# Counting (hyperedge, node) pairs: PSUM sums zeroed by ScalarE after each bucket in place of a running sum and its differences

## The chip, the cores and the metric

One Trainium2 chip, one core. The kernel runs as one launch. The metric is device time in microseconds (us), lower is better; the median of the runs of the kernel before is 8388.39 us.

## What is computed

The whole kernel is a graph network: a hypergraph attention layer over 106,250 edges between 6,250 nodes and 1,250 hyperedges, a layer norm, a graph convolution with a mixture of 64 experts behind it, and another norm. The change lies in the part that prepares the attention layer. Cut to what matters there:

```
alpha = leaky_relu(sum(concat(x_i, x_j) * att))        # for every edge (node, hyperedge), 8 heads
alpha = exp(alpha - segment_max(alpha, node))
alpha = alpha / (segment_sum(alpha, node) + EPS)
D = segment_sum(ones, node);  B = segment_sum(ones, edge)
```

The logit of an edge depends only on its node and its hyperedge. So the kernel does not go over single edges here: it counts how often each pair (node, hyperedge) occurs, and adds the logarithm of that count to the pair's logit. For each bucket of 128 nodes this is a table of 128 x 1251 counts (1,250 hyperedges and one column for all others). What a later stage reads from DRAM is minus the logarithm of the count, with a very large value (the mark) where the count is zero, and the sum of all counts over the buckets (`k.total`), and, for each node, its degree (`k.degrun`).

## The kernel before

The work runs in phases that follow one another. `phase_count` is the third. Before it, `phase_rank` has sorted the edges by source into tiles of 128 edges, each tile belonging to one of 49 buckets of nodes. There are 928 tiles with the padding.

In `phase_count` all five engines work side by side and are tied together by semaphores:

- VectorE (DVE) makes two one-hot tables for each tile: `onehot_node` (128 x 128, line 562) and `onehot_edge` (128 x 1251, line 563). It has room for four groups of four tiles, and waits on `s_used` before it writes a group again.
- TensorE (PE) multiplies the two, three matmuls for each tile (line 582), into `run`, three banks of PSUM that hold the counts. After each group of four tiles it waits for its own last matmul (line 585) before it hands the group back. Ahead of every second tile it waits on `s_go`.
- SyncE (SP) reads from a table which bucket the next two tiles belong to, waits on `s_evac` until the buckets ahead of it are out of PSUM, and adds to `s_go` (lines 514 to 519).
- ScalarE (ACT) waits at a bucket's end for its last matmul and copies `run` to `snap` (`snapshot`, line 602). The sums are never zeroed: `run` is a running sum over all buckets. ACT then takes the logarithm of the bucket's counts (line 609), makes the mark from it (`no_edge`, line 613), and stores the finished table (line 618).
- GpSimd (POOL) subtracts the last snapshot from this one, which gives the bucket's own counts (line 536), and later the logarithm from the mark (line 529). Between these it issues the indirect DMAs that scatter the edges sorted by target, seven for each bucket (line 108).

The last snapshot of the running sum is the sum over all buckets, and is stored as such (line 630). The degrees come out as a running sum too, and `phase_softmax` takes differences of them (line 781).

## Time and profile before

| | us |
|---|---|
| median of 3 runs (8385.6 to 8392.65) | 8388.39 |
| the profiled execution, its own time | 8388.24 |
| its span in the trace | 8386.6 |
| `phase_count`, first one-hot to last matmul | 1493 to 2364.5 |

How to read it: the profile shows one execution. Its span starts and ends within 2 us of the device time. An engine's busy time counts its instructions, not its waiting; a share of the whole span is a mean over twelve phases that are bound by different engines, so the stage has to be cut out first. TensorE's granted clock stands as a share of full speed: 1.00 is 2.4 GHz and 0.50 is 1.2 GHz.

### The profile page before, as it was taken

Reading aid. Unit: us, or ns where it says so; the run is one execution under the profiler, and the core shown is the slowest. Engines: PE = TensorE matmul, PEld = TensorE weight load, DVE = VectorE, ACT = ScalarE, POOL = GpSimd, SP = SyncE. Lnnn points to the kernel's source line nnn. Section 1 sums busy time; section 2 is a strip of 40 time slices with the busy share of each in tenths; the row PEclk is TensorE's granted clock in tenths of the full one; section 3 lists DMA queues with packets and bytes.
Section 4 is the critical chain, followed back from the end, with each engine's and each line's share of the span. In section 5 each row is a group of like instructions: output and inputs, shape, how many; then the busy total and the mean of one; then the engine's idle time right before and its main releaser. Section 6 shows DMA issues by size and latency. Waiting matters only on the chain. (4 is left out here: it accounts for less than half of the span.)

```text
span 8386.6 us, 96348 instructions
## 1 busy us (share of the span) xinstructions
PE 4008.3 (48%) x19182; PEld 2473.1 (29%) x19183; DVE 4035.2 (48%) x7542; ACT 2002.2 (24%) x3720; POOL 4428.6 (53%) x4044
## 2 busy tenths in 40 slices
PE   7611110566643333355555552355545570888820
PEld 2100000233210000144444442233333350666620
DVE  5200000899989999945555557322222242111127
ACT  0000000122269999711111110000000021222201
POOL 0277777677745555466666662576666504000042
PEclk6555555899976666567777776666666685999965
DMA  0000000011110000044444444533323402777731
GB/s 9 9 9 8 9 8 1 34 40 37 40 59 28 28 28 29 25 86 81 81 80 81 80 82 75 198 88 87 88 86 86 77 0 68 235 234 236 234 111 44
DMA packets 363033, 612.40 MB, mean 73 GB/s; under 512 B 101060, under 2 KB 233095, under 8 KB 362984
## 3 DMA queue, kind: packets, MB, share of 16 engines
q0 software_dynamic: 159408, 295.77, 16.2%
q1 hardware_dynamic: 196376, 284.10, 10.6%
q10 hardware_dynamic: 7200, 32.03, 1.0%
q14 instruction: 36, 0.29, 0.0%
q8 instruction: 13, 0.21, 0.0%
HBM read 506.74 MB, written 104.90 MB: 73 GB/s over the span
## 5 line engine op out<-in xcount | busy, mean ns | idle before, releaser
L955 POOL DMA_INDIRECT rowsS<-hyperedge_rows,idxS x928 | 995.2, 1072 | 606.0 <-issue 309.8
L108 POOL DMA_INDIRECT slots_by_target<-pay,target_slot x831 | 963.2, 1159 | 660.1 <-PE OE L877 428.7
L1286 POOL DMA_INDIRECT rows<-h_table,idx x928 | 960.6, 1035 | 598.0 <-DVE idx L1320 345.5
L108 POOL DMA_INDIRECT slots_by_source<-pay,source_slot x831 | 880.9, 1060 | 579.0 <-issue 579.0
L1304 PE MATMUL pm<-rows,ohT 128*128 128x257 f32 x1856 | 707.8, 541 | 854.4 <-issue 339.5
L1304 PEld LDWEIGHTS pm<-rows,ohT 128*128 128x128 f32 x1856 | 468.7, 270 | 1093.2 <-issue 1014.1
L877 PE MATMUL OE<-Pb,xs 128*32 128x512 f32 (+1 forms) x2352 | 411.4, 864 | 736.8 <-DVE xs L741 534.0
L582 PE MATMUL running<-onehot_edge,onehot_node 128*128 128x512 bf16 (+1 forms) x2784 | 595.9, 362 | 275.6 <-SPq L519 95.1
L1008 PE MATMUL pmS<-rowsS,ohS 128*128 128x256 f32 x1856 | 652.3, 515 | 11.2 <-DVE rowsS L1123 11.2
L722 DVE SCALAR_TENSOR_TENSOR Pb<-negative_b,ai,low 128x1251 f32<-128x1251 f32 x392 | 585.5, 1513 | 15.3 <-ACT low L808 15.3
L1337 DVE TENSOR_TENSOR big<-big,pm 128x257 f32 x464 | 196.2, 423 | 816.0 <-issue 609.9
L729 DVE CUSTOM_DVE_ANT_0 Pb<-Pb,log_counts_in 128x1251 f32<-128x1251 f32 x392 | 560.0, 1447 | 0.0
L562 DVE TENSOR_SCALAR onehot_node<-iota,edges 128x128 bf16<-128x128 f16 x928 | 527.9, 569 | 15.7 <-PEq L586 8.9
L1863 POOL DMA_DIRECT2D expert_outputs<-ye x161 | 87.0, 540 | 839.3 <-issue 447.2
L814 ACT ACTIVATE Pb<-Pb,ntop 128x1251 f32<-128x1251 f32 x392 | 523.6, 1336 | 11.2 <-DVE ntop L729 5.2
L808 ACT ACTIVATE low<-negative_b,ai 128x1251 f32<-128x1251 f32 x392 | 516.8, 1331 | 15.8 <-DVE Pb L722 5.1
L563 DVE TENSOR_SCALAR onehot_edge<-iota,edges 128x1251 bf16<-128x1251 f16 x928 | 515.6, 556 | 2.4 <-issue 2.4
L1008 PEld LDWEIGHTS pmS<-rowsS,ohS 128*128 128x128 f32 x1856 | 484.2, 274 | 99.9 <-issue 11.9
L433 PE MATMUL pX<-W,xT 128*128 128x256 f32 x236 | 120.7, 667 | 783.4 <-issue 773.2
L582 PEld LDWEIGHTS running<-onehot_edge,onehot_node 128*128 128x128 bf16 x2784 | 262.7, 102 | 609.1 <-issue 442.8
L1848 DVE COPY ye<-pY 128x256 f32<-128x256 f32 x161 | 68.3, 424 | 768.5 <-PE pY L1803 768.5
L995 PE MATMUL pU<-uq,ohTS 128*128 128x16 bf16 x2784 | 106.7, 172 | 658.4 <-ACT uq L1047 534.0
(298 smaller groups left out, 6495.9 us busy)
## 6 DMA issues: line engine op xcount, KB each, us to landing
w<-in_L_gnn_w_dram SPq DMA_DIRECT2D x322, 512.0 KB
negative_log_counts<-log_counts ACTq DMA_DIRECT2D x49, 625.5 KB
log_counts_in<-negative_log_counts SPq DMA_DIRECT2D x49, 625.5 KB
expert_inputs<-zeroE SPq DMA_DIRECT2D x23, 896.0 KB
xt<-expert_inputs SPq DMA_DIRECT2D x161, 128.0 KB
expert_outputs<-ye POOLq DMA_DIRECT2D x161, 128.0 KB, 4.4
rowsS<-hyperedge_rows,idxS POOLq DMA_INDIRECT x928
rows<-h_table,idx POOLq DMA_INDIRECT x928
```

The costliest lines, as they stand in the source:

```text
L108: self.pool.indirect_dma_start(self.table[:, :], bass.IndirectOffsetOnAxis(ap=self.slot[:, c:c + 1], axis=0), self.pay[:, c, :], None, bou ...
L562: dve.tensor_scalar(ohn[:, u, q, :], k.iota16[:, 0:P], e[:, 0:1], None, ALU.is_equal).then_inc(s_oh, 1)
L563: dve.tensor_scalar(ohe[:, u, q, :], k.iota16[:, :], e[:, 1:2], None, ALU.is_equal).then_inc(s_oh, 1)
L582: last = pe.matmul(run[:, c:c + w], ohn[:, u, q, :], ohe[:, u, q, c:c + w], start=False, stop=True, skip_group_check=True)
L722: dve.scalar_tensor_tensor(Pb[:, h, :], nb[:, h, :], ai[:, u, h:h + 1], low[:, h % HALF, :], ALU.subtract, ALU.min).then_inc(s_x, 1)
L729: dve.tensor_tensor_reduce(Pb[:, h, :], Pb[:, h, :], lc[:, u, :], 1.0, CEIL, ALU.add, ALU.min, ntop[:, u, h:h + 1]).then_inc(s_m, 1)
L808: act.activation(low[:, h % HALF, :], nb[:, h, :], ACT.Identity, bias=ai[:, u, HEADS + h:HEADS + h + 1], scale=0.2).then_inc(s_low, 1)
L814: act.activation(Pb[:, h, :], Pb[:, h, :], ACT.Exp, bias=ntop[:, u, h:h + 1], scale=-1.0, accum_out=asum[:, u, h:h + 1]).then_inc(s_e, 1)
L955: pool.indirect_dma_start(rows[:, u, q, :], None, k.OEB[:, :], bass.IndirectOffsetOnAxis(ap=idx[:, u, q:q + 1], axis=0), bounds_check=boun ...
L1008: last = pe.matmul(pm[:, (u % 2) * (Q // 2) + g, 0:FEAT], oh[:, u % B, q, :], rows[:, u % B, q, 0:FEAT], start=(q % 2 == 0), stop=(q % 2 = ...
L1286: pool.indirect_dma_start(rows[:, u, q, 0:FEAT], None, k.H[:, :], bass.IndirectOffsetOnAxis(ap=idx[:, u, q:q + 1], axis=0), bounds_check=b ...
L1304: last = pe.matmul(pm[:, (u % 2) * (Q // 2) + g, 0:FEAT + 1], oh[:, u, q, :], rows[:, u, q, :], start=(q % 2 == 0), stop=(q % 2 == 1))
```

## The change

`run` now holds one bucket at a time. After ACT has copied `run` to `snap`, it writes zeros over `run` (line 612 of the changed kernel) and only then lets the next bucket start. The two GpSimd subtractions are gone. ACT takes the logarithm straight from `snap`, makes the mark, negates the logarithm with a third instruction, and stores it. The mark is added to the stored table in DRAM by a DMA that accumulates (`join`), and so is each snapshot to `k.total`; both are issued by GpSimd. Each accumulating DMA into `k.total` waits until the one before it has landed, and `join` waits until the stored table has landed. `k.total` is filled with zeros at the start. The degrees need no differences any more.

```
--- before
+++ after
@@ phase_count: sync
+            sp.dma_start(k.total[:, :], zero[:, :]).then_inc(s_fill, 16)
@@ phase_count: gpsimd
-            def mask(b):
-                pool.wait_ge(s_ln, b * 2 + 2)
-                pool.tensor_tensor(lc[:, b % 2, :], none[:, b % 2, :], lc[:, b % 2, :], ALU.subtract).then_inc(s_neg, 1)
+            def join(b):
+                pool.wait_ge(s_ln, b * 2 + 2)
+                pool.wait_ge(s_LC[b % 2], 16 * (b // 2) + 16)
+                pool.dma_start(k.LC[b, :, :], none[:, b % 2, :], accum_op=ALU.add).then_inc(s_join[b % 2], 16)
+            pool.wait_ge(s_fill, 32)
             for b in range(NTILE):
                 u = b % 2
                 pool.wait_ge(s_snap, b + 1)
-                if b >= 2:
-                    pool.wait_ge(s_LC[u], 16 * (b // 2))
-                pool.tensor_tensor(lc[:, u, :], snap[:, u, :], snap[:, 1 - u, :], ALU.subtract).then_inc(s_diff, 1)
+                if b:
+                    pool.wait_ge(s_total[1 - u], 16 * ((b - 1) // 2) + 16)
+                pool.dma_start(k.total[:, :], snap[:, u, :], accum_op=ALU.add).then_inc(s_total[u], 16)
                 scatter.columns(b * PER, b * PER + PER // 2)
                 if b:
-                    mask(b - 1)
+                    join(b - 1)
                 scatter.columns(b * PER + PER // 2, (b + 1) * PER)
@@ phase_count: scalar
-            def snapshot(b, u):
+            def snapshot(b, u, joined):
                 ends = act.value_load(k.ends[0:1, bass.ds(b, 1)], min_val=1, max_val=NT)
                 act.wait_ge(s_mm, ends + 1)
-                if not isinstance(b, int) or b >= 1:
-                    act.wait_ge(s_diff, b)
+                if joined is not None:
+                    act.wait_ge(s_total[u], joined)
                 act.activation(snap[:, u, :], run[:, 0:HC], ACT.Copy, accum_out=k.degrun[:, bass.ds(b, 1)]).then_inc(s_snap, 1)
                 act.wait_ge(s_snap, b + 1)
-                act.sem_inc(s_evac, 1)
+                act.activation(run[:, 0:HC], zero[:, :], ACT.Copy).then_inc(s_evac, 1)
-            def logs(b, u):
-                act.wait_ge(s_diff, b + 1)
-                act.activation(lc[:, u, :], lc[:, u, :], ACT.Ln, bias=tiny[:, 0:1]).then_inc(s_ln, 1)
+            def logs(b, u, joined):
+                if joined is not None:
+                    act.wait_ge(s_LC[u], joined)
+                act.activation(lc[:, u, :], snap[:, u, :], ACT.Ln, bias=tiny[:, 0:1]).then_inc(s_ln, 1)
                 act.wait_ge(s_ln, b * 2 + 1)
+                if joined is not None:
+                    act.wait_ge(s_join[u], joined)
                 act.activation(none[:, u, :], lc[:, u, :], ACT.Relu, bias=tiny[:, 1:2], scale=-1e28).then_inc(s_ln, 1)
-            def store(b, u):
+                act.wait_ge(s_ln, b * 2 + 2)
+                act.activation(lc[:, u, :], lc[:, u, :], ACT.Copy, scale=-1.0).then_inc(s_neg, 1)
                 act.wait_ge(s_neg, b + 1)
                 act.dma_start(k.LC[bass.ds(b, 1), :, :].rearrange("a p n -> (a p) n"), lc[:, u, :]).then_inc(s_LC[u], 16)
             with act.Fori(1, NTILE // 2) as i:
                 for u in range(2):
                     b = i * 2 + u
-                    store(b - 2, u)
-                    snapshot(b, u)
-                    logs(b - 1, 1 - u)
+                    snapshot(b, u, i * 16)
+                    logs(b, u, i * 16)
@@ phase_softmax: vector
-            o(dve.tensor_copy(k.deg[:, 0:1], k.degrun[:, 0:1]))
-            o(dve.tensor_tensor(k.deg[:, 1:], k.degrun[:, 1:], k.degrun[:, 0:NTILE - 1], ALU.subtract))
+            o(dve.tensor_copy(k.deg[:, :], k.degrun[:, :]))
```

On ACT, one bucket of the loop stood like this before (the names are the tiles; `snap` is the snapshot, `running` the sums in PSUM, and what stands behind "waits" are semaphores):

```order
L602 REGISTER_ALU [waits counted,bucket_counts_ready]
L602 ACTIVATE snap,running_degree<-running 128x1251
L603 REGISTER_ALU
L609 ACTIVATE log_counts<-log_counts,tiny 128x1251 [waits count_copied,bucket_counts_ready]
L610 ISA
L613 ACTIVATE no_edge<-log_counts,tiny 128x1251 [waits log_counts_ready]
L618 ISA [waits negative_log_counts_ready]
L618 DMA negative_log_counts<-log_counts 128x1251
```

And so in the changed kernel, on ACT at the same place:

```order
L607 REGISTER_ALU [waits counted]
L609 REGISTER_ALU [waits totals_joined0]
L609 ACTIVATE snap,running_degree<-running 128x1251
L610 REGISTER_ALU
L612 ACTIVATE running<-zero_counts 128x1251 [waits count_copied]
L619 ACTIVATE log_counts<-snap,tiny 128x1251 [waits log_counts_stored0]
L620 ISA
L625 ACTIVATE no_edge<-log_counts,tiny 128x1251 [waits log_counts_ready,no_edge_joined0]
L626 REGISTER_ALU
L628 ACTIVATE log_counts<-log_counts 128x1251 [waits log_counts_ready]
L631 ISA [waits negative_logs_ready]
L631 DMA negative_log_counts<-log_counts 128x1251
```

Two ACTIVATE instructions are new in a bucket, L612 and L628. L612 stands between the snapshot and the release of the next bucket, and the waits on POOL's results have become waits on DMAs of the bucket two before.

On POOL, one bucket before:

```order
L536 TENSOR_TENSOR log_counts<-snap 128x1251 [waits log_counts_stored0,count_copied]
L108 DMA slots_by_target<-pay,target_slot 118784x2 x3
L529 TENSOR_TENSOR log_counts<-no_edge,log_counts 128x1251 [waits log_counts_ready]
L108 DMA slots_by_target<-pay,target_slot 118784x2 x4
L536 TENSOR_TENSOR log_counts<-snap 128x1251 [waits log_counts_stored1,count_copied]
```

On POOL in the changed kernel, at the same place:

```order
L540 DMA total_counts<-snap 128x1251 [waits totals_joined1,count_copied]
L108 DMA slots_by_target<-pay,target_slot 118784x2 x3
L532 DMA negative_log_counts<-no_edge 128x1251 [waits log_counts_stored1,log_counts_ready]
L108 DMA slots_by_target<-pay,target_slot 118784x2 x4
L540 DMA total_counts<-snap 128x1251 [waits totals_joined0,count_copied]
```

Each of the two subtractions has become the issue of an accumulating DMA at the same place among the scatters.

## Rows read from the trace of the kernel before

**Rows 1.** The page: busy tenths in 40 equal slices, and the granted clock.

```profile
DVE  5200000899989999945555557322222242111127
PEclk6555555899976666567777776666666685999965
```

**Rows 2.** Busy time by stretch of `phase_count`: stretch, length, engines (instructions), granted clock, DMA.

```profile
1520.50:2324.50 804.00, 552.20 (x2586) 243.43 (x2586) 795.07 (x1708) 189.73 (x191) 622.57 (x431) 0.93 0.11 38
2324.50:2364.50 40.00, 30.66 (x144) 13.86 (x144) 36.03 (x88) 6.66 (x6) 16.16 (x10) 0.91 0.12 48
```

**Rows 3.** Waits of PE, 1520.5 to 2324.5: total us, times, longest.

```profile
PE running L582 <- SPq L519: 88.1, 76, 3.1
PE running L582 <- DVE onehot_node L562: 66.4, 76, 4.2
PE running L582 <- DVE onehot_edge L563: 64.0, 68, 2.6
PE running L582 <- PE running L582: 11.2, 19, 0.9
```

**Rows 4.** Groups by line and shape, same stretch: busy us, mean ns, idle before.

```profile
L562 DVE TENSOR_SCALAR onehot_node<-iota,edges 128x128 bf16<-128x128 f16 x854 | 500.5, 586 | 8.9 <-PEq L586 8.9
L563 DVE TENSOR_SCALAR onehot_edge<-iota,edges 128x1251 bf16<-128x1251 f16 x854 | 475.8, 557 | 0.0
L582 PE MATMUL running<-onehot_edge,onehot_node 128*128 128x227 bf16 x862 | 237.0, 275 | 0.0
L536 POOL TENSOR_TENSOR log_counts<-snap 128x1251 f32<-128x1251 f32 x48 | 135.5, 2823 | 134.0 <-ACT snap L602 132.5 <-issue 1.3
L529 POOL TENSOR_TENSOR log_counts<-no_edge,log_counts 128x1251 f32<-128x1251 f32 x47 | 133.8, 2847 | 0.6
```

**Rows 5.** In order of time, DVE and POOL around a subtraction: start, duration.

```profile
1811.42 3.30 DVE L562 TENSOR_SCALAR onehot_node<-iota,edges 128x128 bf16<-128x128 f16 x1
1811.81 2.85 POOL L529 TENSOR_TENSOR log_counts<-no_edge,log_counts 128x1251 f32<-128x1251 f32 x1
...
1816.33 0.26 DVE L562 TENSOR_SCALAR onehot_node<-iota,edges 128x128 bf16<-128x128 f16 x1
...
1816.96 0.41 DVE L562 TENSOR_SCALAR onehot_node<-iota,edges 128x128 bf16<-128x128 f16 x1
```

**Rows 6.** In order of time, PE at a bucket's end: start, duration, idle before.

```profile
1954.30 1.23 PE L582 MATMUL running<-onehot_edge,onehot_node 128*128 128x512 bf16 x6 [0.55 <-DVE onehot_node L562]
1957.27 1.23 PE L582 MATMUL running<-onehot_edge,onehot_node 128*128 128x512 bf16 x6 [1.74 <-issue]
1959.00 2.31 PE L582 MATMUL running<-onehot_edge,onehot_node 128*128 128x512 bf16 x12 [0.51 <-SPq L519]
1961.81 2.31 PE L582 MATMUL running<-onehot_edge,onehot_node 128*128 128x512 bf16 x12 [0.51 <-DVE onehot_node L562]
```

**Rows 7.** In order of time, ACT at the same bucket's end.

```profile
1955.74 1.21 ACT L602 ACTIVATE snap<-running 128x1251 f32<-128x1251 f32 x1 [10.33 <-PE running L582]
1956.85 0.20 ACT L602 ACTIVATION_READ_ACCUMULATOR snap<-running  x1
1957.24 1.34 ACT L609 ACTIVATE log_counts<-log_counts,tiny 128x1251 f32<-128x1251 f32 x1 [0.20 <-issue]
```

**Rows 8.** In order of time, PE: bursts that follow longer idle stretches.

```profile
1536.10 4.33 PE L582 MATMUL running<-onehot_edge,onehot_node 128*128 128x512 bf16 x12 [4.24 <-DVE onehot_node L562]
...
1573.83 2.30 PE L582 MATMUL running<-onehot_edge,onehot_node 128*128 128x512 bf16 x12 [2.41 <-DVE onehot_edge L563]
...
1605.66 3.63 PE L582 MATMUL running<-onehot_edge,onehot_node 128*128 128x512 bf16 x12 [2.28 <-DVE onehot_node L562]
...
1933.74 1.92 PE L582 MATMUL running<-onehot_edge,onehot_node 128*128 128x512 bf16 x6 [2.03 <-DVE onehot_node L562]
1936.57 4.33 PE L582 MATMUL running<-onehot_edge,onehot_node 128*128 128x512 bf16 x12 [0.90 <-DVE onehot_edge L563]
...
2007.90 3.13 PE L582 MATMUL running<-onehot_edge,onehot_node 128*128 128x512 bf16 x12 [2.97 <-SPq L519]
```

**Rows 9.** GpSimd's direct DMAs of 128 x 256 f32 (another phase): issue and landing.

```profile
L1863 POOL DMA_DIRECT2D expert_outputs<-ye x161: 539/539/609, 7143.1 to 8034.8; - x161
...
DMA to landing us min/median/max: 2.0/4.4/6.0
```

**Rows 10.** One store of a finished table, us by us: the last two columns are DMA share and GB/s.

```profile
1815.00:1816.00 1.00, 0.68 (x3) 0.23 (x3) 1.00 (x5) 0.00 (x0) 1.00 (x1) 1.00 0.30 125
1816.00:1817.00 1.00, 0.10 (x2) 0.11 (x2) 1.00 (x5) 0.00 (x0) 0.70 (x2) 1.00 1.03 425
1817.00:1818.00 1.00, 1.00 (x7) 0.51 (x7) 1.00 (x5) 0.00 (x0) 0.69 (x2) 1.00 0.30 92
```

More of the change, by code:

```diff
@@ L486, in phase_count @@
         tiny = sb("tiny", [P, 2], F32)
+        zero = sb("zero_counts", [P, HC], F32)
         fill = sb("fillD", [P, NT, 2], F32)
@@ L532, in _ @@
                 pool.wait_ge(s_snap, b + 1)
[L533 to L536 removed]
+                if b:
+                    pool.wait_ge(s_total[1 - u], 16 * ((b - 1) // 2) + 16)
+                pool.dma_start(k.total[:, :], snap[:, u, :], accum_op=ALU.add).then_inc(s_total[u], 16)
                 scatter.columns(b * PER, b * PER + PER // 2)
                 if b:
[L539 removed]
+                    join(b - 1)
                 scatter.columns(b * PER + PER // 2, (b + 1) * PER)
[L541 removed]
+            join(NTILE - 1)
             scatter.finish()
+            pool.wait_ge(s_total[(NTILE - 1) % 2], 16 * ((NTILE - 1) // 2) + 16)
+            for u in range(2):
+                pool.wait_ge(s_join[u], 16 * ((NTILE + 1 - u) // 2))
         @block.vector
         def _(dve):
[L546 removed]
+            dve.memset(zero[:, :], 0.0).then_inc(s_z, 1)
             dve.memset(fill[:, :, 0:1], -1.0).then_inc(s_z, 1)
@@ L618, in store @@
                 act.dma_start(k.LC[bass.ds(b, 1), :, :].rearrange("a p n -> (a p) n"), lc[:, u, :]).then_inc(s_LC[u], 16)
-            snapshot(0, 0)
-            snapshot(1, 1)
-            logs(0, 0)
+            for b in range(2):
+                snapshot(b, b, None)
+                logs(b, b, None)
             with act.Fori(1, NTILE // 2) as i:
@@ L624, in _ @@
                     b = i * 2 + u
-                    store(b - 2, u)
-                    snapshot(b, u)
-                    logs(b - 1, 1 - u)
-            store(NTILE - 3, 0)
-            snapshot(NTILE - 1, 0)
-            act.dma_start(k.total[:, :], snap[:, 0, :]).then_inc(s_tot, 16)
-            logs(NTILE - 2, 1)
-            store(NTILE - 2, 1)
-            logs(NTILE - 1, 0)
-            store(NTILE - 1, 0)
-            act.wait_ge(s_tot, stored)
-            act.wait_ge(s_LC[0], 16 * (NTILE // 2 + 1))
-            act.wait_ge(s_LC[1], 16 * (NTILE // 2))
+                    snapshot(b, u, i * 16)
+                    logs(b, u, i * 16)
+            snapshot(NTILE - 1, 0, 16 * (NTILE // 2))
+            logs(NTILE - 1, 0, 16 * (NTILE // 2))
 def phase_softmax(nc, k):
```

13 lines of the change are left out of this document (6 added, 7 removed).

## The prediction, made before the changed kernel had run

> **What bounds the kernel now.** The page's slices come first: DVE is at 8 or 9 tenths in the slices of `phase_count` and at 4 to 5 in most later ones [rows 1]. So the stage is cut out and read alone. Between the first and the last snapshot lie 804 us and 48 buckets, 16.75 us each; DVE is busy for 795 of them, PE for 552 [rows 2]. PE still waits: 130.4 us for the one-hots, 88.1 us for SP's release at the buckets' ends, 11.2 us for itself [rows 3]. DVE waits for almost nothing (8.9 us) [rows 4]. So DVE bounds the stage.
>
> Why DVE is busy is in the means. A one-hot of 128 columns takes 586 ns on average, more than one of 1251 columns [rows 4]. The timeline tells why: where nothing disturbs it, a new tile starts after 0.63 us (1816.33 to 1816.96), but the one-hot that meets GpSimd's subtraction takes 3.30 us, and ends when the 2.85 us on GpSimd end [rows 5]. Two subtractions of 2.8 us stand in each bucket [rows 4], so they hold DVE for about 5.2 us of the 16.75. That is the cover under which everything else hides today.
>
> Once DVE is free, PE is next. A bucket has 18 tiles (862 third matmuls in 48 buckets [rows 4], a few records missing), so DVE would need 18 x 0.63 = 11.4 us. PE at full clock starts four tiles every 2.81 us (1959.00 to 1961.81: 2.31 of matmuls, 0.51 until it has seen its own last one) [rows 6], so 4.5 x 2.81 = 12.65 us, and a gap at the bucket's end comes on top. The new bound is PE and the hand-over, not DVE.
>
> **The subtractions go.** DVE gets its 5.2 us a bucket back and falls to 11.4 us. Beyond the point where PE bounds, at 12.65 us and the gap, this is worth nothing. DVE can be up to sixteen tiles ahead, so it fills during the gap and is not waited for after it.
>
> **The hand-over grows by a zeroing.** Today PE is idle for 1.74 us at a bucket's end [rows 6]: the snapshot starts 0.21 us after the last matmul, and PE runs again 1.53 us after that start (1955.74 to 1957.27) [rows 6, 7]. In the changed kernel the zeroing takes the place of the logarithm, which starts 1.50 us after the snapshot does. No zeroing into PSUM stands in this trace. Its bounds are the snapshot, 1.21 us, and the logarithm, 1.34 us, both 1251 columns [rows 7]; I take 1.34, since it reads SBUF as the logarithm does. From the end of the snapshot's last part (1957.05) to PE's start are 0.22 us, which I keep. So PE starts 1.50 + 1.34 + 0.22 = 3.06 us after the snapshot, and the gap is 0.21 + 3.06 = 3.27 us.
>
> With 18 tiles a bucket, every second bucket ends in the middle of a group of four, where the gap adds 3.27 and splitting a burst 0.15 (two of 1.23 for one of 2.31 [rows 6]); every other one ends with a group and swallows its 0.51. Mean: 3.09 us. The period at full clock is 12.65 + 3.09 = 15.74 us, 1.01 less than now, and over 48 buckets 48 us would be saved.
>
> **TensorE's clock.** This term decides. The stage has a granted clock of 0.93 on average now [rows 2], so part of it already runs at 1.2 GHz. Which part, the bursts show: after 4.24 us of idle time twelve matmuls take 4.33 us instead of 2.31; after 2.97 us 3.13; after 2.28 us 3.63; after 2.41 us nothing is lost; and after 2.03 us six take 1.92 instead of 1.23, and the twelve behind them 4.33 [rows 8]. The losses are 2.02, 0.82, 1.32, 0.00 and 2.71 us. Today most gaps are 0.5 or 1.74 us and DVE's stalls of about 2.2 us hide what they cost. In the changed kernel every bucket holds a gap of 3.27 us, nearest to the rows of 2.97 and 4.24, and what the clock costs lies on the path. Bounds: nothing, if the clock holds, and 2.71 us. I take the mean of the four that lost time, 1.72 us a bucket. The period becomes 17.46 us, 0.71 more than now: 48 x 0.71 = +34 us.
>
> The Trainium skill bears on this (TensorE: Matmul & The Clock Gate, "HAM oscillation — how this bites in real kernels"): a kernel whose bursts are short against the waits between them goes cold and pays half clock again at every burst, not once. By that rule each of the 48 gaps is paid for, as in the sum; by the rows alone it could be fewer, since one gap of 2.41 us cost nothing.
>
> **ACT's other new work.** The negation adds one instruction of at most 1.34 us [rows 7]. ACT is idle for over 10 us before a snapshot [rows 7] and after the change has zeroing, logarithm, mark and negation, 1.50 + 4 x 1.46 = 7.3 us from the snapshot's start, in a period of 17. It costs nothing; without that cover it would be 1.46 us a bucket.
>
> **The accumulating DMAs.** Two for each bucket, of 625 KB. GpSimd's issue: the nearest row is 0.54 us for a direct DMA of 128 rows [rows 9], against 2.8 us of arithmetic that goes, so POOL has more room than before. Landing is the unknown. Below stands 2.0 us, the shortest landing of a small direct DMA [rows 9]; a plain store of a table keeps the DMA engines for some 2 us [rows 10]. Above, an accumulate reads its target as well as writing it: three times the longest landing, 3 x 6.0 = 18 us. I take 3 x 4.4 = 13 us at the most likely upper end and probably under 10. What queues behind it: POOL waits for the total of the bucket before, issued one period (17 us) ago; ACT's snapshot waits for the total of two buckets ago; its mark waits for the join of two buckets ago, issued about 6 us after a snapshot and wanted 4 us after the next, some 15 us later. Under 15 us of landing nothing waits. Cost: 0.
>
> **The ends.** After the last snapshot PE has 48 tiles of padding (144 matmuls) and takes 40.0 us now [rows 2]. Without the subtractions it needs 3.06 + 12 x 2.81 = 36.8 us: -3. The tail of ACT and POOL (last store, last join) fits into these 37 us: 7.3 + 6.0 + 13 = 26. Zeroing `k.total` at the start is one more DMA, waited for only by POOL: 0. The dropped difference in `phase_softmax` is well under 1 us: 0. Other phases are untouched.
>
> **Sum.** -48 (period at full clock) + 82 (clock, 48 x 1.72) - 3 (end) = +31 us. The profiled execution took 8388.24 us, the median is 8388.39, so both give the same base: about 8419 us.
>
> **Rivals.**
> - *The clock holds, and it is faster.* This ends on the other side. If the gap costs up to 0.6 us of clock a bucket, the time is 8388 - 51 = 8337 to 8366 us. For it speaks that 2.41 us cost nothing and that PE gets denser between the gaps (0.82 of the time in matmuls). Against it, that all three idle stretches nearest to 3.3 us or above lost something. It turns at a clock cost of 1.07 us a bucket (51 / 48). Chance 0.2.
> - *The gain and the clock cancel.* A cost of 0.7 to 1.4 us a bucket gives 8371 to 8405, no change that can be told. The 0.82 us after 2.97 us of idle time stands for it. Chance 0.2.
> - *The accumulates land late.* If one takes over 17 us, each bucket lasts as long as the landing, since each total waits for the last: at 20 us, 48 x (20.5 - 16.75) = +180, 8568 us. For it: two such DMAs, seven scatters and a store share the rings. Against it: the stage uses 0.11 of the DMA engines [rows 2]. Chance 0.08.
> - *A little of both*, joins late by 1 to 3 us in some buckets on top of the clock: 8440 to 8520. Chance 0.07.
>
> The Trainium skill has a price for the landing (DMA: Bandwidth & Descriptors, "Anatomy of one DMA — SWDGE (gpsimd) path"): about 2 us and the bytes at 436 GB/s. For 640,512 bytes that is an estimate of 3.5 us for a plain copy, and the waits would all stay hidden, as in the sum. No run here shows an accumulate yet.
>
> **How the numbers follow.** The forecast itself, a clock cost of 1.4 to 2.7 us a bucket, 8405 to 8467, has 0.45 and is the likeliest; its own range is 8405 to 8455. What a measurement of this kernel can tell from no change is about 0.2%, 17 us. Slower: 0.45 + 0.08 + 0.07 = 0.6; same 0.2; faster 0.2. For eight in ten the range reaches over the second case, most of the first rival and part of the fourth: 8348 to 8480.
>
> **What would show each step.** DVE's mean for `onehot_node` falls from 586 ns to about 260 and its busy share well under 0.99; PE waits hardly at all for the one-hots. The gap at a bucket's end is about 3.3 us. `running<-zero_counts` takes 1.2 to 1.35 us. The granted clock in the stage falls from 0.93 to about 0.8. The snapshots stand 17.5 us apart. POOL never waits long for `totals_joined`. I am wrong if the granted clock stays at 0.9 with gaps of 3.3 us (then faster), or if ACT or POOL wait for DMAs at the buckets' ends (then far slower).

## The result, and the profile of the changed kernel

The changed kernel is slower: 8462.98 us (7 runs, 8449.19 to 8471.12) against 8384.33 for the kernel before (8 runs, 8380.57 to 8392.65), ratio 1.0091, 95% interval [1.0079, 1.0102]. The forecast was 31 us slower, the measurement 79. The sign holds; the size is off by 48 us, and the time lies near the upper end of the range.

The page of the changed kernel, busy tenths in the same 40 slices:

```profile
DVE  5200000666679999955555556422222242111127
PEclk6555555888876666667777776566666685999965
```

Against [rows 1], DVE falls from 8 and 9 tenths to 6 and 7 in the count stage. The stretch between the first and the last snapshot, and the one behind it, as in [rows 2] (length; PE, PEld, DVE, ACT, POOL busy; granted clock, DMA share, GB/s):

```profile
1520.40:2397.30 876.90, 585.69 (x2586) 258.31 (x2586) 560.91 (x1723) 306.89 (x290) 446.44 (x431) 0.88 0.54 105
2397.30:2436.40 39.10, 29.00 (x144) 13.66 (x144) 23.15 (x72) 6.33 (x6) 10.53 (x10) 0.96 0.37 66
```

The 48 buckets take 18.27 us each, 16.75 before: 73 us more. DVE was busy for 795 us and is now for 561, PE for 552 and now 586, and PE is idle for 291 us, where it was for 252. The rest of the kernel is within 4 us. The waits of the same stretch, as in [rows 3] (total us, times, longest):

```profile
PE running L589 <- SPq L521: 110.3, 70, 3.1
PE running L589 <- DVE onehot_edge L570: 95.2, 63, 3.0
PE running L589 <- PE running L589: 45.2, 66, 1.9
PE running L589 <- DVE onehot_node L569: 33.2, 32, 2.5
DVE onehot_node L569 <- PEq L593: 277.8, 171, 5.9
POOL total_counts L540 <- ACT snap L609: 369.4, 48, 45.6
POOL slots_by_target L108 <- DMA total_counts<-snap: 7.9, 26, 0.3
```

DVE, which waited for almost nothing, now waits 278 us for PE. So where the view puts a wait of PE down to DVE, PE waited for several semaphores, and DVE's was not the one that was late: the one-hots of every tile ahead of which PE was idle had been finished at least 8.5 us before. GpSimd waits for its accumulating DMAs 7.9 us in all, never over 0.3. The groups by line, as in [rows 4] (busy us, mean ns, idle before):

```profile
L569 DVE TENSOR_SCALAR onehot_node<-iota,edges 128x128 bf16<-128x128 f16 x861 | 239.6, 278 | 316.0 <-PEq L593 277.8 <-issue 36.7
L589 PE MATMUL running<-onehot_edge,onehot_node 128*128 128x227 bf16 x862 | 246.7, 286 | 0.0
L612 ACT ACTIVATE running<-zero_counts 128x1251 f32<-128x1251 f32 x48 | 58.4, 1217 | 5.6
L540 POOL DMA_DIRECT2D total_counts<-snap x48 | 51.8, 1079 | 369.4 <-ACT snap L609 369.4
```

One bucket in order of time (start, duration, idle before), PE, then ACT, then GpSimd, to be laid beside [rows 6] and [rows 7]:

```profile
1902.71 2.31 PE L589 MATMUL running<-onehot_edge,onehot_node 128*128 128x512 bf16 x12 [0.53 <-DVE onehot_edge L570]
1908.04 3.87 PE L589 MATMUL running<-onehot_edge,onehot_node 128*128 128x512 bf16 x12 [3.02 <-DVE onehot_edge L570]
1912.78 2.30 PE L589 MATMUL running<-onehot_edge,onehot_node 128*128 128x512 bf16 x12 [0.87 <-DVE onehot_node L569]
1915.59 2.31 PE L589 MATMUL running<-onehot_edge,onehot_node 128*128 128x512 bf16 x12 [0.50 <-issue]
1919.71 2.31 PE L589 MATMUL running<-onehot_edge,onehot_node 128*128 128x512 bf16 x12 [1.82 <-SPq L521]
```

```profile
1905.22 1.21 ACT L609 ACTIVATE snap<-running 128x1251 f32<-128x1251 f32 x1 [10.81 <-PE running L589]
1906.64 1.22 ACT L612 ACTIVATE running<-zero_counts 128x1251 f32<-128x1251 f32 x1
1907.80 1.32 ACT L619 ACTIVATE log_counts<-snap,tiny 128x1251 f32<-128x1251 f32 x1
```

```profile
1906.83 1.28 POOL L540 DMA_DIRECT2D total_counts<-snap  x1 [6.02 <-ACT snap L609]
1908.41 1.04 POOL L108 DMA_INDIRECT slots_by_target<-pay,target_slot  x1 [0.30 <-issue]
...
1912.02 1.10 POOL L532 DMA_DIRECT2D negative_log_counts<-no_edge  x1
1913.43 1.13 POOL L108 DMA_INDIRECT slots_by_target<-pay,target_slot  x1 [0.31 <-DMA total_counts<-snap]
...
1917.44 0.97 POOL L108 DMA_INDIRECT slots_by_target<-pay,target_slot  x1 [0.30 <-issue]
```

The hand-over is as forecast: 3.02 us of idle, the zeroing 1.22 us in it, then twelve matmuls in 3.87 us instead of 2.31. The 0.87 us behind those twelve is the turn of PE's loop: the program goes back to the loop's start after every fourth group of four tiles, and there PE is idle for 0.87 to 0.92 us, in the kernel before too. What the forecast does not have stands last: PE's group ends at 1917.90, while GpSimd issues the last of four scatters, and the next one starts 1.82 us later, not 0.50.

### The profile page after: what moved, and what is told of

It is laid out like the page before. It is cut to its first block and busy times, and to the rows that moved or that the text cites. A ratio compares the mean times of both kernels' runs of the same rounds, so it can differ in the third digit from the quotient of the medians.

```text
span 8454.8 us, 96589 instructions
## 1 busy us (share of the span) xinstructions
PE 4043.1 (48%) x19182; PEld 2490.5 (29%) x19183; DVE 3789.8 (45%) x7541; ACT 2119.9 (25%) x3818; POOL 4244.3 (50%) x4044
## 5 line engine op out<-in xcount | busy, mean ns | idle before, releaser
L1309 PE MATMUL pm<-rows,ohT 128*128 128x257 f32 x1856 | 726.3, 553 | 830.4 <-issue 319.0
L589 PE MATMUL running<-onehot_edge,onehot_node 128*128 128x512 bf16 (+1 forms) x2784 | 629.0, 380 | 316.0 <-SPq L521 117.1
L882 PEld LDWEIGHTS OE<-Pb,xs 128*32 128x32 f32 x2352 | 109.3, 161 | 1040.6 <-issue 1040.6
```

What stands on the lines that cost most here:

```text
L589: last = pe.matmul(run[:, c:c + w], ohn[:, u, q, :], ohe[:, u, q, c:c + w], start=False, stop=True, skip_group_check=True)
L882: last = pe.matmul(OE[CH * j:CH * j + CH, g, c:c + w], xs[:, h, :], Pb[:, h, c:c + w], start=False, stop=True, skip_group_check=True)
L1309: last = pe.matmul(pm[:, (u % 2) * (Q // 2) + g, 0:FEAT + 1], oh[:, u, q, :], rows[:, u, q, :], start=(q % 2 == 0), stop=(q % 2 == 1))
```

## The account that the experiments are read by

For each kernel the rows of PE's timeline between the first and the last snapshot (49 snapshots, 48 periods) were added up: busy time, idle stretches that hold a snapshot (the hand-over), and all others. *Late* is the time from the modelled end of a group's last matmul to PE's next step, its own wait for that matmul, less 0.04 us (what it is when nothing disturbs it), over the 216 groups. All in us a bucket. The hand-over counts all 49 stretches whole, so a row's parts add up to 0.03 to 0.09 more than its period. The runs stood on several chips, on which the kernel before itself took between 8347 and 8396 us; so the ratios to it on the same chip are what compares.

| kernel | ratio | period | PE busy | hand-over | other idle | of it and the hand-over, late |
|---|---|---|---|---|---|---|
| before | 1 | 16.75 | 11.51 | 1.92 | 3.35 | 0.25 |
| changed | 1.0091 | 18.27 | 12.20 | 3.11 | 3.02 | 0.57 |
| e1 no accumulates | 1.0192 | 20.17 | 13.04 | 3.06 | 4.13 | 1.64 |
| e2 no join | 1.0199 | 19.87 | 13.08 | 3.11 | 3.74 | 0.72 |
| e3 no zeroing | 0.9939 | 15.93 | 11.11 | 1.80 | 3.06 | 0.39 |
| e4 join only | 0.9942 | 15.77 | 11.16 | 2.00 | 2.65 | 0.31 |
| e5 changed, again | 1.0087 | 18.31 | 12.31 | 3.11 | 2.95 | 0.46 |
| e6 late scatters | 1.0218 | 17.77 | 12.12 | 3.11 | 2.59 | 0.00 |
| e7 same, no accumulates | 1.0202 | 17.43 | 12.05 | 3.06 | 2.39 | 0.00 |
| e8 zeroed twice | 1.0170 | 19.69 | 12.64 | 4.47 | 2.67 | 0.25 |
| e9 scatters after store, no accumulates | 1.0189 | 20.23 | 12.90 | 4.18 | 3.21 | 1.57 |
| e10 scatters after store | 1.0099 | 18.27 | 12.28 | 3.50 | 2.54 | 0.32 |
| e11 more on SyncE | 1.0090 | 18.52 | 12.30 | 3.18 | 3.11 | 0.46 |
| e12 join only, again | 0.9950 | 15.96 | 11.30 | 1.96 | 2.74 | 0.39 |
| e13 spaced, no accumulates | 1.0028 | 17.44 | 12.02 | 3.06 | 2.42 | 0.01 |
| e14 changed, spaced | 1.0041 | 17.48 | 11.97 | 3.11 | 2.46 | 0.01 |
| e15 join only, spaced | 1.0029 | 16.98 | 11.69 | 2.91 | 2.41 | 0.00 |
| e16 before, unbroken | 1.0232 | 21.08 | 13.07 | 2.20 | 5.85 | 3.54 |

(e6 and e7 move work into a later phase, so their ratio and their period answer different questions.)

## First experiments: one part of the change at a time

**e1 and e2.** e1 has neither accumulating DMA and none of the waits on them; it leaves the mark out of the logarithms and the totals at zero. e2 keeps the one into the totals and leaves out the mark.

```diff
 def join(b):
     pool.wait_ge(s_ln, b * 2 + 2)
     pool.wait_ge(s_LC[b % 2], 16 * (b // 2) + 16)
-    pool.dma_start(k.LC[b, :, :], none[:, b % 2, :], accum_op=ALU.add).then_inc(s_join[b % 2], 16)
...
-    pool.dma_start(k.total[:, :], snap[:, u, :], accum_op=ALU.add).then_inc(s_total[u], 16)   # e1 only
...
```

> The changed kernel without both accumulating DMAs, and without the waits on them; this leaves the marks of empty pairs out of the tables and leaves the totals at zero. Measured so far: 8384 us before, 8463 us changed. Theory 1 (the longer hand-over with the zeroing and TensorE's lower clock behind it make the whole loss; the accumulating DMAs are hidden): no change from 8463, within 10 us. Theory 2 (the accumulating DMAs stretch TensorE's idle time between groups of four tiles, which is 3.02 us a bucket in the changed kernel and 2.0 by the count of groups): 30 to 47 us come back, 8416 to 8433 us, and the idle gaps of 1.1 to 2.5 us between groups are gone.

> The changed kernel without the accumulating DMA that adds the mark (the marks of empty pairs are left out of the tables); the accumulates into the totals stay. Theory 1: 8463 us, as the changed kernel. Theory 2: the long gaps stand about 12 us after a snapshot, when this DMA is in flight, so most of the 30 to 47 us come back with it alone: about 8430 us.

e1: 8517.48 us (8502.26 to 8518.89), ratio 1.0192 [1.0175, 1.0209]; e2: 8516.59 (8507.99 to 8521.87), 1.0199 [1.0182, 1.0216]. Taking work away made the kernel slower than the changed one, by 1%, which no theory had expected. The DMA share of the stage falls to 0.09 in e1 and 0.30 in e2, from 0.54, and that bought nothing: the accumulates' traffic is not what costs.

**e3 and e4.** e3 leaves the zeroing out (its counts run on from bucket to bucket). e4 is the kernel before with ScalarE's negation and the accumulating join, and nothing else of the change; it joins the mark of a bucket one bucket later, and it computes the whole reference.

```diff
-                act.activation(run[:, 0:HC], zero[:, :], ACT.Copy).then_inc(s_evac, 1)
+                act.sem_inc(s_evac, 1)
```

```diff
 # e4, from the kernel before
-                pool.tensor_tensor(lc[:, b % 2, :], none[:, b % 2, :], lc[:, b % 2, :], ALU.subtract).then_inc(s_neg, 1)
+                pool.wait_ge(s_LC[b % 2], 16 * (b // 2) + 16)
+                pool.dma_start(k.LC[b, :, :], none[:, b % 2, :], accum_op=ALU.add).then_inc(s_join[b % 2], 16)
...
-                if b:
-                    mask(b - 1)
+                if b >= 2:
+                    mask(b - 2)
...
+                act.activation(lc[:, u, :], lc[:, u, :], ACT.Copy, scale=-1.0).then_inc(s_neg, 1)
...
```

> The changed kernel with the zeroing left out and the next bucket released right after the snapshot, so the counts stay a running sum over the buckets and are wrong. Theory 1 (zeroing costs 1.3 us of hand-over and about 1.4 us of lost clock in each bucket): the gap is 1.74 us again, the granted clock of the stage is back above 0.92, and 48 x 2.7 = 130 us come back: 8320 to 8345 us, well below the kernel before. Theory 2 (only the 1.3 us themselves are the zeroing's; the clock falls for other reasons): 48 x 1.3 = 62 us come back, about 8400 us.

> The kernel before with one part of the change alone: the mark is joined by ScalarE's negation and an accumulating DMA, so one of GpSimd's two subtractions goes; the running sum, the difference on GpSimd and the early release stay, nothing is zeroed. Theory 1 (vector engine freed by 2.8 us a bucket, TensorE next at 12.65 + 1.56 of gap + under 1 of clock, about 15 us a bucket against 16.75): 48 x 1.8 = 85 us faster than before, about 8300 us (8280 to 8325). Theory 2 (the accumulating DMA stretches TensorE's gaps by 0.6 us or more in each bucket): about 8330 to 8345 us. If arithmetic on GpSimd were not what holds the vector engine: no change, 8384.

e3: 8301.5 us (8299.95 to 8310.42), ratio 0.9939 [0.9922, 0.9955]. The zeroing's 1.22 us cost 2.34 us a bucket: 1.31 in the hand-over and 1.09 in PE's busy time, its clock. On the first chip the ratio would be 8333 us, inside what Theory 1 gave. e4: 8301.2 (8293.36 to 8311.56), ratio 0.9942 [0.9925, 0.9959]: a version that beats both kernels. It takes one of GpSimd's two subtractions off DVE and puts nothing on the hand-over. The gain is smaller than it looks beside the text above, which is in us of the first chip: there the ratio would be 8336 us, outside Theory 1's 8280 to 8325 and inside Theory 2's range, and a bucket takes 15.77 us, not 15. The accumulate is not shown to be the reason: 0.31 us of it are late completions, and 0.36 is the turn of PE's loop. e3 has lost both subtractions and is no faster than e4, so the second one's going bought nothing that can be told.

## Second: where the scatters stand

**e5 to e8.** The changed kernel itself, as a control; all target scatters moved out of the stage into the softmax phase, with the accumulates (e6) and without (e7, mark and totals left out); and the zeroing done twice (e8).

```diff
-PER = 7
-HALVES = 5
+PER = 0
+HALVES = 9
```

```diff
+                act.activation(run[:, 0:HC], zero[:, :], ACT.Copy).then_inc(s_once, 1)
+                act.wait_ge(s_once, b + 1)
                 act.activation(run[:, 0:HC], zero[:, :], ACT.Copy).then_inc(s_evac, 1)
```

> The changed kernel itself, on the chip of this comparison, since the four kernels before it ran on another chip than its first run did. Both theories: a ratio to the kernel before of about 1.009 (1.008 to 1.010), and a period of 18.3 us a bucket.

> The changed kernel with GpSimd's scatters of the counting stage (343 of 831) moved into the softmax stage, nine instead of five for each half bucket. The counting stage is to be read from the trace (period 18.27 us a bucket in the changed kernel, 3.02 us of it idle between groups of four). Theory A (the gaps between groups over the 2.0 us of the count are the accumulating DMAs', or belong to the loops themselves): the period stays at 18.0 us or above. Theory B (SyncE's and TensorE's sequencers run slowly while GpSimd issues scatters: in the trace without accumulates SyncE's instructions, 0.03 to 0.3 us each elsewhere, take 0.7 us each for 7 us of every bucket, beside the scatters): no such stretch, the gaps between groups fall to about 2.3 us, the period to 17.3 to 17.6 us. The time of the whole depends on what nine scatters do to the softmax stage, of 1156 us.

> The changed kernel without the scatters in the counting stage and without both accumulating DMAs (this leaves out the marks of empty pairs and the totals): the hand-over with the zeroing alone, nothing on GpSimd. Theory B: period 17.3 to 17.5 us, as with late scatters alone. Theory A with the DMAs as the cause: only here the period falls, to 17.5. If it stays above 18, neither scatters nor accumulates stretch the gaps.

> The changed kernel with the zeroing done twice, one after the other: the gap at a bucket's end grows by 1.2 to 1.4 us to 4.5 us. If the gap's own length were all, 48 x 1.4 = +67 us over the changed kernel. If every microsecond of gap is also paid in clock, as between no zeroing and one (8301 to about 8430 on that chip, 2.7 us a bucket), more: +80 to +130 us. If the clock is already lost at every bucket, +55 to +70 us.

e5: 8466.25 us (8455.77 to 8475.14), 1.0087 [1.0070, 1.0104]. e6: 8574.65 (8572.55 to 8579.22), 1.0218 [1.0201, 1.0235]; e7: 8565.65 (8550.51 to 8570.06), 1.0202 [1.0185, 1.0219]; both are slower as wholes, since the scatters lengthen the later phase by some 135 to 145 us, but their count stage is what they were made for: 17.77 and 17.43 us a bucket. With nothing on GpSimd (e7) the stage runs within 0.03 us of the forecast 17.46. e6 stands between the two theories (17.3 to 17.6, or 18.0 and above). So the missed time belongs to GpSimd's DMA issues in the stage, the scatters above all; the accumulates are worth 0.34 us a bucket there, and 0.04 in the pair e14 and e13 below. No completion is late in either. e8: 8532.25 (8531.41 to 8541.48), 1.0170 [1.0153, 1.0187]: the second zeroing adds 1.36 us to the hand-over and 0.33 to PE's busy time, so 66 us for 48 instructions of 1.22 us, as forecast for a clock that is already lost at every bucket.

## Third: SyncE as the cause, refuted

In the changed kernel and e1, SyncE's instructions (it releases PE pair by pair) take up to 0.7 us each, the reads of its table up to 1.4 us in e1, in a stretch of about 7 us beside the scatters. My theory was that SyncE starves PE there. e9 moves e1's scatters behind the bucket's store; e10 does so with the accumulates kept; e11 gives SyncE one more instruction a pair.

```diff
                 # e9, e10; e9 without the accumulating DMAs
-                scatter.columns(b * PER, b * PER + PER // 2)
-                if b:
-                    join(b - 1)
-                scatter.columns(b * PER + PER // 2, (b + 1) * PER)
-            join(NTILE - 1)
+                join(b)
+                scatter.columns(b * PER, (b + 1) * PER)
```

```diff
+                    sp.sem_inc(s_spare, 1)    # e11
                     sp.sem_inc(s_go, 1)
```

> The kernel of e1 (no accumulating DMAs) with the target scatters of each bucket all issued after GpSimd has seen that bucket's log counts stored, some 8 to 10 us after the snapshot, where in e1 the first of them follow the snapshot directly. The same instructions, the same packets, another place. Theory B (SyncE, which releases the pairs of edges tiles to TensorE, steps slowly beside GpSimd's DMA issues, and it starves TensorE most where it has no lead yet, right after a snapshot): SyncE has gathered some 3 us of lead when the scatters come, the gaps between groups of four fall from e1's 4.13 us a bucket to about 2.5 and the time from 1.019 of the kernel before to 1.000 to 1.008. Rival: the load of the scatters costs the same wherever they stand in the bucket: 1.017 to 1.021.

> The changed kernel with both accumulating DMAs kept, but the join of a bucket's own logarithms awaited first and all the bucket's target scatters after it (about 9 to 17 us after the snapshot). Theory B: the column totals' accumulate alone stands in the first 8 us, SyncE keeps its lead, the gaps between groups fall from 2.95 to about 2.4 us a bucket, and the time from 1.009 to 1.000 to 1.006 of the kernel before. Rival (placement is of no account, or the late scatters push the next bucket's accumulate back): 1.007 to 1.015.

> The changed kernel with one more semaphore increment on SyncE for each pair of edge tiles, on a semaphore that nobody waits for. Where SyncE steps at its ordinary rate it costs well under 0.1 us a pair and TensorE never sees it, since SyncE's pair takes 0.9 us and TensorE's 1.4. Theory B: in the slow stretches it costs 0.7 us a pair, for the 3 or 4 pairs that fall into one, so the gaps between groups grow by 1 to 2.5 us a bucket and the time to 1.015 to 1.023 of the kernel before. Rival (SyncE's slow steps only accompany TensorE's gaps, which something else makes, as TensorE's own sequencer): within 0.1% of the changed kernel, 1.008 to 1.010.

> The kernel of e4 once more, in more rounds and beside other kernels: the kernel before, its column totals and running difference on GpSimd, no zeroing, and only the mark joined to the logarithms by ScalarE's negation and an accumulating DMA. Theory B and the account of the change (the zeroing gives back more than the difference freed) both say 0.9942 of the kernel before again, within 0.992 to 0.996. Rival: e4's gain belonged to that chip: 0.998 to 1.002.

e9: 8506.95 us (8502.41 to 8511.31), 1.0189 [1.0174, 1.0205]. e10: 8426.95 (8421.32 to 8436.77), 1.0099 [1.0084, 1.0115]. e11: 8423.79 (8417.06 to 8427.24), 1.0090 [1.0074, 1.0105]. All three contradict the theory as the cause of the loss. In e9 SyncE's slow instructions (0.4 us or more over the median of their kind) add up to 22 us in the stage, where e1 has 155, and the kernel is no faster; in e11 SyncE has more to do and nothing changes. e12 repeats e4: 8303.48 (8301.87 to 8314.68, 5 runs), 0.9950 [0.9937, 0.9964].

e9's trace shows what it is. PE, ACT and GpSimd in order of time:

```profile
1932.91 2.31 PE L578 MATMUL running<-onehot_edge,onehot_node 128*128 128x512 bf16 x12 [0.51 <-issue]
1941.42 4.11 PE L578 MATMUL running<-onehot_edge,onehot_node 128*128 128x512 bf16 x11 [6.21 <-SPq L521]
```

```profile
1938.60 1.21 ACT L596 ACTIVATE snap<-running 128x1251 f32<-128x1251 f32 x1 [14.21 <-remote]
```

```profile
1928.41 1.06 POOL L108 DMA_INDIRECT slots_by_target<-pay,target_slot  x1 [12.26 <-DMA negative_log_counts<-log_counts]
...
1936.17 0.97 POOL L108 DMA_INDIRECT slots_by_target<-pay,target_slot  x1 [0.30 <-issue]
```

The bucket's last matmul ends at 1935.22. ACT waits for that alone, and elsewhere starts its snapshot 0.21 us later; here it starts 3.38 us later, and PE itself takes its next step at 1938.46. Two engines see one completion 3.2 us late; the matmul ends beside the sixth of seven scatters in an unbroken row. The trace also records when the semaphore that tells of a finished matmul is updated, and here that is at 1938.43. So the update itself comes late, and the two engines then react at once. Sorted by the place in the row of GpSimd's issue beside which a group ends, the delay is 0.00 for the first four in e1 (40 groups) and 0.9 to 1.7 us on average for the fifth to seventh (55 groups, longest 3.7 us), and never over 0.5 us where GpSimd issues nothing. It is not that DMAs pile up: in e9 and e16 the last packet of the seventh scatter of a row starts 0.73 us behind the end of its issue (median), as that of the second does.

The kernel before has such a row too, and only one. For the first bucket there is no mask to make, so the seven scatters run on:

```profile
1524.99 1.22 POOL L108 DMA_INDIRECT slots_by_target<-pay,target_slot  x1 [0.16 <-issue]
...
1532.95 0.98 POOL L108 DMA_INDIRECT slots_by_target<-pay,target_slot  x1 [0.31 <-issue]
```

Beside them stands the 4.24 us of idle time before 1536.10 [rows 8]: the matmul ended at 1531.86, and its completion was 3.4 us late, the latest of that trace. So are the latest of e3 (4.7 us), e4 (4.6) and e12 (3.3), each beside a row of seven in the first two buckets. The view puts the 4.24 us down to DVE. Shorter rows are not free either: beside the fourth scatter of a row a completion is 0.4 us late on average in the kernel before (16 groups, longest 1.5) and 0.84 in the changed kernel (22 groups, longest 1.6).

e10 does not fit so well. Its seven scatters stand in a row as well, behind the accumulate into the totals, and yet *late* falls to 0.32 us a bucket. Beside the fifth to seventh the delay is 0.5 us on average in e10 (18 groups) and 0.6 in e2 (50 groups), which has that accumulate too; without any it is 1.4 in e1 and 2.3 in e9 (25 groups). Why is open.

## Fourth: breaking the row, and making one

e13 is e1, e14 the changed kernel, e15 is e4, each with GpSimd waiting for the landing of its scatters after the third and the fifth. e16 is the kernel before with one call moved. In the expectations, Theory C is that a row of four or more scatters with nothing between them makes completions late.

```diff
+    def pause(self):
+        g = (self.n - 1) // STEP % 2
+        self.pool.wait_ge(self.done[g], self.landed[g])
...
-                scatter.columns(b * PER, b * PER + PER // 2)
+                scatter.columns(b * PER, b * PER + 3)
+                scatter.pause()
                 if b:
                     join(b - 1)
-                scatter.columns(b * PER + PER // 2, (b + 1) * PER)
+                scatter.columns(b * PER + 3, b * PER + 5)
+                scatter.pause()
+                scatter.columns(b * PER + 5, (b + 1) * PER)
...
```

```diff
 # e16, from the kernel before
-                scatter.columns(b * PER, b * PER + PER // 2)
                 if b:
                     mask(b - 1)
-                scatter.columns(b * PER + PER // 2, (b + 1) * PER)
+                scatter.columns(b * PER, (b + 1) * PER)
```

> The kernel of e1 (no accumulating DMAs, 1.019 of the kernel before) with the seven scatters of a bucket issued as three, two and two, and GpSimd waiting between for the landing of those issued. Theory C, formed after e9 and e11: the semaphore that tells of a finished matmul arrives late, by up to 3.7 us, only after four or more scatters in an unbroken row, and e1 is slower than the changed kernel because nothing breaks the seven. Then the late arrivals are gone, the period falls from 20.17 to 17.4 to 18.0 us, and the time to 1.002 to 1.008. Rival: the delay belongs to the number of scatters issued, or to where they stand, not to the unbroken row: 1.016 to 1.021.

> The changed kernel, accumulating DMAs and all, with the scatters in rows of three, two and two with a wait for landing between them. Theory C: its late arrivals (0.57 us a bucket, worth 27 us, and the clock lost by them) go, period 18.27 to about 17.6, time 1.003 to 1.007. Rival: what is left of the missed 48 us is the accumulating DMAs' own and stays: 1.008 to 1.010.

> The kernel of e4 (0.994 to 0.995 of the kernel before) with the same spacing of the scatters. Theory C: about 0.3 us a bucket of late arrivals go and a little clock with them, 0.991 to 0.994. Rival: its late arrivals are too few to matter, or GpSimd, which now waits as well as subtracts, runs late for the next bucket: 0.994 to 1.000.

> The kernel before with one line moved: GpSimd's second subtraction of a bucket (the mark) stands ahead of the seven scatters and not between the third and the fourth, so that they make an unbroken row of seven. Same instructions. Theory C: late arrivals as in e1, 1 to 1.5 us a bucket, 1.006 to 1.016 of the kernel before. Rival (unbroken rows are of no account): 0.998 to 1.002.

e13: 8422.09 us (8407.02 to 8427.42), ratio 1.0028 [1.0018, 1.0037], from 1.0192. e14: 8428.45 (8421.51 to 8434.98), 1.0041 [1.0027, 1.0055], from 1.0091. e16: 8596.74 (8583.07 to 8604.37), 1.0232 [1.0214, 1.0251], more than the 1.006 to 1.016 expected: *late* is 3.54 us a bucket where 1 to 1.5 was. e16 also starts its scatters later in the bucket; but of the 4.33 us that its period is longer, 3.29 are late completions and 1.56 PE's busy time, and the rest is shorter than before. SyncE's slow instructions add up to 57 us there and to 218 in the changed kernel. e13's same instructions with two waits more are 1.6% faster than e1, and the kernel before, with one call moved, is 2.3% slower. PE's waits in the stage, e1, then e13, then e16:

```profile
PE running L581 <- SPq L521: 198.6, 81, 4.1
PE running L581 <- PE running L581: 47.8, 75, 1.9
PE running L581 <- remote: 45.5, 20, 4.2
```

```profile
PE running L588 <- SPq L525: 164.1, 81, 3.0
PE running L588 <- PE running L588: 38.2, 72, 0.9
...
PE running L588 <- remote: 0.9, 1, 0.9
```

```profile
PE running L581 <- remote: 145.0, 34, 5.4
PE running L581 <- SPq L519: 83.1, 58, 5.4
```

*remote* is the profile's word where it finds no releaser in time: 20 such waits in e1, one in e13, 34 in e16. One group of e16 beside GpSimd:

```profile
1896.83 2.31 PE L581 MATMUL running<-onehot_edge,onehot_node 128*128 128x512 bf16 x12 [0.90 <-DVE onehot_edge L562]
1904.23 4.33 PE L581 MATMUL running<-onehot_edge,onehot_node 128*128 128x512 bf16 x12 [5.10 <-remote]
```

```profile
1895.08 0.98 POOL L108 DMA_INDIRECT slots_by_target<-pay,target_slot  x1 [0.30 <-issue]
...
1901.47 0.97 POOL L108 DMA_INDIRECT slots_by_target<-pay,target_slot  x1 [0.30 <-issue]
```

And in e14, PE around a pause, where the groups follow after 0.51 us again (the 0.92 is the turn of the loop):

```profile
1913.30 3.77 PE L596 MATMUL running<-onehot_edge,onehot_node 128*128 128x512 bf16 x12 [0.92 <-SPq L525]
1917.57 2.31 PE L596 MATMUL running<-onehot_edge,onehot_node 128*128 128x512 bf16 x12 [0.51 <-PE running L596]
1920.39 2.31 PE L596 MATMUL running<-onehot_edge,onehot_node 128*128 128x512 bf16 x12 [0.50 <-SPq L525]
```

e15: 8417.05 us (8412.60 to 8428.62), 1.0029 [1.0017, 1.0040], slower than e4 and outside both ranges. Its late completions are gone (0.31 to 0.00), but GpSimd also subtracts there and is now late itself:

```profile
ACT no_edge L626 <- DMA negative_log_counts<-no_edge: 374.0, 46, 10.8
...
ACT snap L614 <- POOL log_counts L542: 103.6, 34, 3.8
```

The mark waits for the landing of a join that is issued late, and the snapshot, which had waited for PE, waits 34 times for the subtraction. A pause is free only while GpSimd has time to spare.

## Why the prediction was wrong

- **DVE is freed: right.** The mean of `onehot_node` fell from 586 to 278 ns, DVE's share of the stretch from 0.99 to 0.64, and it waits 278 us for PE. The 130.4 us that PE was said to wait for the one-hots were read too simply: by tiles, the one-hot had just been finished (less than 0.3 us before) in 26 of PE's 262 idle stretches, 40 us in all. In the changed kernel the same two rows still say 128.4 us, and none of it is DVE's.
- **The hand-over: right, a little high.** 3.02 to 3.09 us measured against 3.27; the zeroing takes 1.217 us, the lower of its bounds, where I had taken 1.34.
- **The clock's price: right.** PE is busy 12.20 us a bucket; 18 tiles at full clock are 4.5 x 2.31 = 10.40. The difference is 1.80 against 1.72 forecast. Some luck is in it: without the late completions it is 1.57 (e14), and the 1.72 was the mean of four rows from 0.82 to 2.71. The rule cited there (the Trainium skill, TensorE: Matmul & The Clock Gate, "HAM oscillation — how this bites in real kernels", short bursts between waits pay again at each) agrees with the trace: each of the 48 buckets lost over 1 us of it, where in the kernel before 27 lost over 0.5 and in e3, without the zeroing, 14 did; e3's mean is 0.71. The granted clock fell to 0.88, not to about 0.8: 1.80 us lost are 3.6 us at half clock in a period of 18.27, which by itself makes 0.90.
- **ACT's negation: right.** ACT still waits 10.81 us before a snapshot.
- **Landing of the accumulates: right that nothing waits.** The total's DMA, issued at 1906.83, had landed by 1913.43, so within 6.6 us; the longest wait for one was 0.3 us. In e15, where ACT waits for the join, it can go on 6.0 to 7.0 us after the join's issue began (44 waits, median 6.2). That is under the 13 us taken as the upper end. The estimate of 3.5 us from the Trainium skill (DMA: Bandwidth & Descriptors, "Anatomy of one DMA — SWDGE (gpsimd) path") was for a plain copy; for the accumulate the measured 6.2 decides.
- **The period at full clock: wrong, and this is the step that failed.** I took "PE at full clock starts four tiles every 2.81 us", with 0.51 us of idle time for each group, from rows in which nothing disturbed it. In every second bucket the hand-over swallows one of these 4.5 idles, so 4.0 stand outside it, 2.04 us a bucket; measured are 3.02. Two terms are missing. The larger is 0.57 us of completions seen late behind GpSimd's unbroken scatters: in e14, where only these are gone, the 3.02 are 2.46. The other is the turn of PE's loop: 47 of the 191 idles outside the hand-over take at least 0.87 us, 0.36 us a bucket more. It was there before and could have been read off: the 0.90 us before 1936.57 is one [rows 8]. The hand-over gives 0.16 back. In the kernel before, GpSimd's subtractions broke the seven scatters into three and four. The change put one short DMA issue in that place, and I had booked GpSimd's freed time as room without asking what its scatters do when they run on. *Late* was 0.25 us a bucket before and is 0.57 now.
- **The end: −3 forecast, −0.9 measured** (40.0 to 39.1 us). Small.

The account: the period came out at 18.27, not 17.46, 0.81 x 48 = 39 us. The end adds 2. The other phases gave back 4 in the profiled execution, and the profiled pair differs by 68 us where the medians differ by 79, which is 11 more. Together 48. Spacing the scatters recovers (18.27 - 17.48) x 48 = 38: 0.56 a bucket of idle, and 0.23 of clock that these idles had cost. That this is nearly all of the 39 is chance: the turn of the loop (+0.36) is set off by the hand-over (-0.16) and by a clock term that alone would have been 1.57, not 1.72 (-0.15). *A little of both* names a time that holds the measured one, but its mechanism, joins that land late, did not occur. The 8405 to 8467 of the forecast's own case holds it too, but by a clock cost of up to 2.7 us a bucket, and that was 1.80.

Removing the accumulates made it worse for the same reason: in the changed kernel the join stands between the third and the fourth scatter, in e1 nothing does. e13 shows it: it differs from e1 only in the two waits.

**What stays open.** That unbroken indirect DMA issues make completions arrive late is shown both ways (e13, e14, e16); how, is not. The semaphore's own update is what comes late: for the late groups it is recorded 2.0 us (e1, 39 groups) and 3.8 us (e16, 51 groups) behind the matmul's modelled end, in the median, for the others 0.014, and PE steps 0.03 us behind it. But the profile models the ends of matmuls, so a matmul that ended late and an update that was sent late look alike. Why an accumulate ahead of the row makes the delays shorter (e2, e10) is open as well. In e2 the late completions explain 0.72 us of a bucket's other idle time of 3.74, and 0.56 is left over what e14 has. Of this, 0.49 stands inside groups, ahead of a pair of tiles (27 idle stretches, 0.01 us a bucket in the changed kernel), and 0.31 of that ended within 0.4 us of SyncE's release: the longest, 2.97 us before 1848.38, lasted through six of SyncE's instructions that came 0.7 us apart. So SyncE can hold PE after all, in e2, though not in the changed kernel. Whether one shorter pause would improve e4 wasn't tried.

## What to carry to other kernels

Work on an engine may be what keeps that engine's own DMA issues apart: before arithmetic is taken from GpSimd, look at what then runs back to back, and break a row of indirect DMAs after three or so if the engine has time to spare. An instruction put between the last matmul of one burst and the first of the next costs its length and the clock: here 1.22 us turned into 2.34, and a second one like it into 1.38 (e8), since most of the clock was already lost. Of a change with two parts test each alone: this one's join was a gain of 0.5 to 0.6% (e4, e12), and its zeroing gave back more than that.

## What the hardware showed that was not expected

- Beside the fourth or a later one of indirect scatters issued back to back by GpSimd (1.27 us apart), a matmul's completion was seen up to 3.7 us late in e1 and 4.9 us in e16, by PE and ScalarE alike; where GpSimd waits for landing after the third and the fifth (e13, e14) never over 0.3 us.
- SyncE's instructions, usually 0.02 to 0.3 us, took up to 0.7 us each beside the scatters, reads of its table up to 1.4 us (e1). It cost nothing that e9 or e11 could show, and some 0.3 us a bucket in e2. SyncE's release of a pair in the changed kernel (minimum, median, maximum ns):

```profile
L521 SPq EVENT_SEMAPHORE  x464: 2/17/727, 1502.0 to 2426.5; - x155
```

- Each accumulating DMA of 625 KB raised the DMA share of the stage by 0.21 to 0.24 (0.09 in e1, 0.30 in e2, 0.54 with both), about 4 us of all 16 engines a bucket, over twice the 1.8 us that the plain store and the scatters take together in e1 (0.09 x 20.17). It delayed PE by at most 0.34 us a bucket (e6 against e7).
